# Perceiver block: the softmax sums of the two 16-head attentions taken in the same pass as the weighted values

## What was changed

The weights of `weighted` carry, in each strip of 32 columns, the values of two heads and, in the other two blocks of 8 columns, ones for these two heads, so that one pass gives numerators and sums. The tile `ones4` goes; the ones are written once into the empty blocks of `vm`. A strip's result is now 4 heads in two halves of columns: in one half heads 0 and 1 have their values and heads 2 and 3 of the block their sums, in the other half the reverse. ScalarE copies both halves of `O_ps` to SBUF with a factor of 0 or 1 for each partition (`halves`), VectorE adds the other half with the opposite factors, which sorts sums into `nd4[:, 0]` and numerators into `nd4[:, 1]`, takes the reciprocal of the sums, and moves it by 16 partitions within each 32 (`stream_shuffle`); GpSimd multiplies.

```diff
 # GpSimd
+            def divided(u, c):
+                b = (c - 3) % 2
+                pool.wait_ge(d_rs, u - 2)
+                nc.gpsimd.tensor_tensor(oT4[b][:, :], nd4[b][:, 1, :], rs4[b][:, :], ALU.mult).then_inc(d_on, 1)
...
+                if alive(k, c - 3):
+                    divided(u, c)
 # ScalarE, after the copies of q and k and before the second exponential
+                if alive(k, c - 2):
+                    act.wait_ge(d_o, u - 1)
+                    if alive(k, c - 4):
+                        act.wait_ge(d_on, u - 3)
+                    for i in range(2):
+                        ins = nc.scalar.activation(nd4[c % 2][:, i, :], O_ps[:, (1 - i) * P:(2 - i) * P], ID,
+                                                   scale=halves[:, 0:1])
+                    ins.then_inc(d_nd, 1)
 # VectorE
                 if alive(k, c - 2):
-
-                    dve.wait_ge(d_o, u - 1)
-                    if alive(k, c - 3):
-                        dve.wait_ge(d_ys, u - 2)
-                    v.reciprocal(rd4[c % 2][:, :], O_ps[:, P:2 * P]).then_inc(d_rden, 1)
-                    dve.wait_ge(d_rden, u - 1)
-                    v.tensor_tensor(oT4[c % 2][:, :], O_ps[:, 0:P], rd4[c % 2][:, :], MUL).then_inc(d_on, 1)
+                    dve.wait_ge(d_nd, u - 1)
+                    v.scalar_tensor_tensor(nd4[c % 2][:, :, :], O_ps[:, 0:2 * P].rearrange("p (h q) -> p h q", h=2),
+                                           halves[:, 1:2], nd4[c % 2][:, :, :], MUL, ADD).then_inc(d_sorted, 1)
+                    dve.wait_ge(d_sorted, u - 1)
+                    v.reciprocal(rd4[c % 2][:, :], nd4[c % 2][:, 0, :]).then_inc(d_rden, 1)
                 if alive(k, c - 4):
                     dve.wait_ge(d_upd, u - 3)
+                    if k is not None:
+                        dve.wait_ge(d_rden, u - 1)
                     tile = u - 4 - stage_of(k, c - 4) * TILES
                     v.bn_stats(stats[:, bass.ds(tile * 6, 6)], xt(tile))
+                if alive(k, c - 2):
+                    if k is None:
+                        dve.wait_ge(d_rden, u - 1)
+                    v.stream_shuffle(rs4[c % 2][:, :], rd4[c % 2][:, :], SWAP).then_inc(d_rs, 1)
 # TensorE
                 if alive(k, c - 3):
-                    pe.wait_ge(d_on, u - 2)
+                    pe.wait_ge(d_sorted, u - 2)
...
-                for part in range(2):
+                for half in range(2):
                     for b in range(2):
-                        for m in range(RH):
+                        for i in range(2):
                             for g in range(RG):
-                                j, h = g % 2 * RH + m, g // 2
+                                j, h, m = g % 2 * RH + 2 * half + i, g // 2, 2 * half + i
                                 strip = slice(g * RC, (g + 1) * RC)
                                 at = 2 * P * m + P * h + 2 * RC * b + RC * (g % 2)
-                                lhs = vm[s][0:keys, at:at + RC] if part == 0 else ones4[0:keys, m * RC:(m + 1) * RC]
-                                ins = mm(O_ps[strip, part * P + b * S:part * P + (b + 1) * S], lhs,
+                                ins = mm(O_ps[strip, half * P + b * S:half * P + (b + 1) * S], vm[s][0:keys, at:at + RC],
                                          probsT[s][0:keys, j // 2, b, j % 2, h * S:(h + 1) * S],
-                                         start=(part == 0 and b == 0 and m == 0), stop=(m == RH - 1),
-                                         skip_group_check=True)
+                                         start=(half == 0 and b == 0 and i == 0), stop=(i == 1), skip_group_check=True)
 # GpSimd, once before stage 4
-            nc.gpsimd.memset(ones4[:, :], 0.0).then_inc(d_ones, 1)
-            pool.wait_ge(d_ones, 3)
-            nc.gpsimd.memset(ones4[:, :].rearrange("p (h x) -> p h x", x=RC + HD)[:, :, 0:HD], 1.0).then_inc(d_ones, 1)
+            pool.wait_ge(d_ones, 2)
+            for s in range(2):
+                for m in range(RH):
+                    windows = vm[s][:, 2 * P * m:2 * P * (m + 1)].rearrange("p (w y) -> p w y", y=RC)
+                    at = HD * ((m + 2) % RH)
+                    nc.gpsimd.memset(windows[:, :, at:at + HD], 1.0).then_inc(d_ones, 1)
```

More of the change, by code:

```diff
@@ L48 @@
 RK = (G + 1) * E
+SWAP = list(range(RC // 2, RC)) + list(range(RC // 2))
 VAR_AT, POW_AT, ROW_AT, RT_AT, PICK_AT, RANK_AT, TABLE_AT, SEND_AT = 7, 8, 9, 10, 13, 14, 14, 15
@@ L116, in perceiver_kernel @@
         hm4 = sb("hm4", [P, RH])
-        ones4 = sb("ones4", [P, RH * (RC + HD)])
+        halves = sb("halves", [P, 2])
         bv4c = sb("bv4c", [P, 2])
@@ L241, in perceiver_kernel @@
         oT4 = pairs("oT4", [P, P])
-        rd4 = pairs("rd4", [P, P])
+        nd4 = pairs("nd4", [P, 2, P])
+        rd4, rs4 = pairs("rd4", [P, P]), pairs("rs4", [P, P])
         ysb = sb("ysb", [P, 4, C + E + RK])
@@ L312, in perceiver_kernel @@
         d_v, d_qm, d_scores, d_nmx, d_sub = sem("d_v"), sem("d_qm"), sem("d_scores"), sem("d_nmx"), sem("d_sub")
-        d_pT, d_pTs, d_o, d_rden, d_on = sem("d_pT"), sem("d_pTs"), sem("d_o"), sem("d_rden"), sem("d_on")
+        d_pT, d_pTs, d_o, d_on = sem("d_pT"), sem("d_pTs"), sem("d_o"), sem("d_on")
+        d_halves, d_nd, d_sorted, d_rden, d_rs = sem("d_halves"), sem("d_nd"), sem("d_sorted"), sem("d_rden"), sem("d_rs")
         d_y, d_xb, d_upd, d_ys, d_vp = sem("d_y"), sem("d_xb"), sem("d_upd"), sem("d_ys"), sem("d_vp")
@@ L797, in _ @@
             act.wait_ge(d_gtok, 2)
-            act.wait_ge(d_ones, 4)
+            act.wait_ge(d_ones, 2 + 2 * RH)
+            act.wait_ge(d_halves, 2)
             def exponential(u, c, k, r):
@@ L1169, in _ @@
             dve.wait_ge(stat_rstd, stat_early(2))
-            v.tensor_reduce(hm4[:, :], hm_sb[:, :].rearrange("p (r h) -> p h r", h=RH), AX_X, ADD)
+            link(v.tensor_reduce(hm4[:, :], hm_sb[:, :].rearrange("p (r h) -> p h r", h=RH), AX_X, ADD))
             dve.wait_ge(d_bvw, 1)
@@ L1185, in shifted @@
                 v.tensor_tensor(dst, scores, spread(top, keys), SUB).then_inc(d_sub, 1)
+            for i in range(2):
+                v.tensor_tensor(halves[:, i:i + 1], hm4[:, 2 * i:2 * i + 1], hm4[:, 2 * i + 1:2 * i + 2], ADD).then_inc(d_halves, 1)
             dve.wait_ge(f_tables, 7)
```

## What the kernel has to compute

```python
# stage 4: queries from x, keys and values from ctx (128 keys), 16 heads of 8
att = softmax(einsum('bhqd,bhkd->bhqk', Q, K) * 16 ** -0.5)
x = x + (einsum('bhqk,bhkd->bhqd', att, V) merged) @ Wo + bo
# stage 5: self attention over x with one global token in front (65 keys), 16 heads of 8
att = softmax(einsum('bhqd,bhkd->bhqk', q * 8 ** -0.5, k))
x = x + (einsum('bhqk,bhkd->bhqd', att, v) merged)[without the token] @ proj_w.T + proj_b
# stage 6: a router picks 2 of 8 experts for each row; gate, up and down products
```

## Baseline

| | us |
|---|---|
| median of 3 runs | 1051.56 (1049.25 to 1052.07) |
| the profiled execution | 1048.23 |
| its span in the trace | 1046.4 |
| busy in the span: TensorE (PE) | 879.2 (84%) |
| VectorE (DVE) | 738.0 (71%) |
| ScalarE (ACT) | 501.4 (48%) |
| GpSimd (POOL) | 489.0 (47%) |

### Profiler output for the unedited kernel

How to read it: one execution, slowest core, us unless ns; L and a number is a source line. 1 busy time by engine, 2 the same in 40 slices (tenths; PEclk the granted TensorE clock), 3 DMA queues, 4 the chain that set the end, 5 groups by cost and what they waited for, 6 DMA issues and landing times.

```text
span 1046.4 us, 39111 instructions
## 1 busy us (share of the span) xinstructions
PE 879.2 (84%) x15591; PEld 742.8 (71%) x15591; DVE 738.0 (71%) x1925; ACT 501.4 (48%) x1390; POOL 489.0 (47%) x643
## 2 busy tenths in 40 slices
PE   1689999869858987999999889999999972399990
PEld 1467777656635766899999788888988861299990
DVE  6879999767875447798888866558777656166664
ACT  1256666544424223555555445466667555144440
POOL 2756666631104042333333534344777547266661
PEclk9589999988959999999999999899999895599995
DMA  7000000008908200000000000000000001488866
GB/s 274 0 2 1 0 0 0 1 1 331 364 2 172 57 0 13 17 12 15 15 15 15 17 4 4 3 0 0 21 20 18 21 21 46 160 229 249 259 178 241
DMA packets 37494, 73.21 MB, mean 70 GB/s; under 512 B 9222, under 2 KB 22911, under 8 KB 37160
## 3 DMA queue, kind: packets, MB, share of 16 engines
q1 hardware_dynamic: 32872, 63.70, 19.7%
q0 software_dynamic: 4544, 8.47, 2.3%
HBM read 43.45 MB, written 33.29 MB: 73 GB/s over the span
## 4 chain that ended last, share of the span: by engine, by line
PE 31%; issue 28%; POOL 22%; DVE 12%; DMA 2%; ACT 2%; POOLq 1%; SPq 0%; DVEq 0%; ACTq 0%
POOL ys L703 6%; POOL xs L650 4%; PE bank L1590 3%; PE quad L1545 3%; PE quad L1447 3%; PE bank L1605 3%; POOL x_sb L685 2%; PE bank L1538 2%; DVE big L1022 2%; POOL x_sb L669 2%; PE bank L1419 2%; PE quad L1568 2%; POOL xn L664 2%; PE quad L1450 2%; POOL rstd L552 1%
## 5 line engine op out<-in xcount | busy, mean ns | idle before, releaser
L676 POOL TENSOR_TENSOR qm<-xT,hm 128x512 f32<-128x512 f32 x64 | 66.6, 1040 | 226.3 <-ACT xT L866 126.1
L1280 DVE TENSOR_REDUCE sm<-quad 128x8 f32<-128x1024 f32 (+1 forms) x128 | 117.1, 956 | 73.7 <-PE quad L1568 73.7
L804 ACT ACTIVATE probsT<-bank 128x512 f32<-128x512 f32 (+1 forms) x256 | 145.8, 595 | 18.5 <-PE bank L1605 18.2
L1605 PE MATMUL bank<-id_sb,big 128*128 128x128 f32 (+1 forms) x1024 | 148.7, 279 | 0.2 <-ACT probsT L804 0.2
L1605 PEld LDWEIGHTS bank<-id_sb,big 128*128 128x128 f32 (+1 forms) x1024 | 118.4, 143 | 3.2 <-issue 0.9
L1185 DVE TENSOR_TENSOR big<-quad,sm 128x1024 f32<-128x1024 f32 (+1 forms) x128 | 116.5, 951 | 0.0
L703 POOL DMA_INDIRECT ys<-ysl,ys_row x78 | 76.5, 980 | 49.8 <-issue 33.1
L1289 DVE RECIPROCAL rd<-bank 128x128 f32<-128x128 f32 x64 | 61.0, 953 | 43.6 <-ACT ysb L844 43.1
L552 POOL TENSOR_TENSOR rstd<-st_v,neg_half 128x8 f32<-128x8 f32 (+1 forms) x12 | 30.4, 2532 | 119.1 <-DVE st_v L939 119.1
L1590 PE MATMUL bank<-probsT,ones 128*32 128x64 f32 (+1 forms) x4096 | 72.9, 220 | 11.2 <-issue 11.2
L1333 DVE SCALAR_TENSOR_TENSOR big<-quad,ctx_sb,big 128x256 f32<-128x256 f32 x78 | 37.7, 484 | 59.0 <-ACT big L902 59.0
(11 more groups left out here) (273 smaller groups left out, 2112.3 us busy)
## 6 DMA issues: line engine op xcount, KB each, us to landing
xs<-rowbuf SPq DMA_DIRECT2D x34, 520.0 KB, 6.7
ctx_sb<-wpack SPq DMA_DIRECT2D x39, 450.0 KB
xr<-xs SPq DMA_DIRECT2D x39, 130.0 KB
ctx_sb<-in_ctx SPq DMA_DIRECT2D x4, 768.0 KB, 8.3
ctxT_s<-in_ctxT SPq DMA_DIRECT2D x32, 96.0 KB, 1.9
x_sb<-in_x SPq DMA_DIRECT2D x4, 512.0 KB, 6.9
ctx_sb<-up_bias SPq DMA_DIRECT2D x4, 512.0 KB, 7.7
feat_T<-ys SPq DMA_DIRECT2D x4, 512.0 KB, 6.6
```

The lines of the kernel that those rows point to most:

```text
L676: nc.gpsimd.tensor_tensor(qm[s][:, :, :, :], xT[s][:, 256:384].rearrange("p (b q) -> p b q", b=2).unsqueeze(2).to_broadcast([P, 2, RH, S]) ...
L804: nc.scalar.activation(pT[(c - 1) % 2][0:keys, r * 512:(r + 1) * 512], T_ps[r % 2][0:keys, :], EXP).then_inc(d_pTs, 1)
L1280: v.tensor_reduce(top, scores, AX_X, MAX).then_inc(d_nmx, 1)
L1605: ins = nc.tensor.transpose(T_ps[r % 2][0:keys, m * P:(m + 1) * P], logits[:, m, :], ident_ap)
```

## Expected

The prediction took TensorE to bound both stages, with VectorE becoming stage 4's bound after the change. Savings of 6 + 4 + 7 + 6 = 23 us gave 1028 us, range 1006 to 1047.

## Timing with the edit

New time over old: 0.9903, so faster.

The changed kernel takes 1042.27 us (median of 5 runs, 1038.9 to 1043.0) against 1051.56 before: a ratio of 0.9903, interval 0.9877 to 0.9929. The profiled execution's span fell from 1046.4 to 1040.5 us.

A forecast was written before the change was run, and what follows sets the result against it.

The forecast's parts named there:

- the loop of stage 4: Stage 4: VectorE needs 6.4 us and becomes the bound; 0.2 us saved in each of some 30 turns, 6 us.
- the router turns: Stage 5: ScalarE did the router's rows in the shadow of the removed pass; 22 turns gain 0.3 us each, 7 us.
- the issue gaps: TensorE: the removed matmuls also had unexplained issue gaps; half the instructions should return about 6 us.
- the turns without router rows: Stage 5: two ScalarE copies before the second exponential leave about half of 0.95 us; 0.45 over ten turns, 4 us.
- The pass is worth about 60 us to TensorE alone: Both stages: one of two 64-matmul passes goes, about 0.95 us a turn; over 62 turns some 60 us, not attainable.
- the base of 5.9: Stage 4: VectorE's busy time before the change, 5.9 us of a turn of about 6.6 us.
- the 0.1 us set down for waits: Stage 4: some 0.1 us a turn for two more waits of VectorE on its own results.
- Slower if the shuffle costs 0.95 us: Stage 4 turn rises to 7.1 us, 15 us more; stage 5 gains only issue gaps: 1061 us; chance of slower 0.09.

## Looking back

### Why the prediction was right in direction and too large

The forecast was 23 us faster, 1028 us; measured were 9.3 us, 1042.27 (ratio 0.9903, 0.9877 to 0.9929). The main cause of the small gain is the place of GpSimd's new multiply. It stood behind GpSimd's scatters, powers and its work on the next tile, and TensorE, with everything behind it, waited for it. With the multiply moved to the front of GpSimd's turn and nothing else changed the kernel took 1017.59 us, ratio 0.9689 (0.9646 to 0.9733): this order cost about 22 us, the two ratios' difference times 1050 us.

That move alone makes the gain 33 us, ten more than the forecast, so the forecast's other terms do not add up either. Of the stretches that it priced highest, the loop of stage 4 gained nothing (6 us forecast) and the router turns lost 5 us (7 us of gain forecast). The changed kernel is faster because of its opening, its change of stages and its last turns, 5.7, 4.1 and 3.8 us, for which the forecast had only the issue gaps and the turns without router rows (6 and 4 us): the right direction is in part luck.

- *The pass is worth about 60 us to TensorE alone.* Borne out: the kernel before with three quarters of the second pass left out, and its work put nowhere, took 994.91 us, some 55 us less than the 1050.63 beside it (ratio 0.9483).
- *In stage 4 VectorE becomes the bound; 6.6 us a turn falls to 6.4, 6 us in all.* The bound is right, the gain is not: the loop took 6.67 us a turn before and 6.68 after. VectorE was busy 6.0 us of a turn before (53.98 of 60 us, times 6.67) and 6.4 after (57.53 of 60, times 6.68), so the added work, 0.4 us, was sized right. But the base of 5.9 was 0.1 too low, and the 0.1 us set down for waits became nearly 0.28: 0.24 ahead of `bn_stats` and 0.03 ahead of the reciprocal, time in which VectorE does nothing. With the multiply put back on VectorE, 0.29 us more work, the turn rose to 7.08; with the shuffle left out it fell to 6.53. With three quarters of the pass left out and nothing added the turn was 6.11, so VectorE's new work took back all of some 12 us in this loop. `bn_stats` itself does not need the reciprocals; no run puts that wait behind it.
- *In router turns ScalarE is the next bound, and each is 0.3 us shorter.* This is the step that failed. The 25 turns of stage 5 ahead of its last five grew from 181.6 to 186.6 us, +0.2 a turn for -0.3 forecast. With the multiply first they took 166.6 us, 0.6 a turn less than before, with ScalarE's work unchanged, so ScalarE was not the bound. (Its 4.7 us were also set beside a turn of 6.6 us; these turns took about 7.0.) The forecast had no term for GpSimd at all, neither for the multiply's time nor for its place in GpSimd's order, though GpSimd was already busy 41.73 of 60 us in these turns. A scatter turn in the trace of the changed kernel shows the loop: reciprocals ready at 743.82 us, multiply at 746.56, TensorE's product at 747.06, ScalarE's copy of q at 748.26, GpSimd's next `qm` (the queries masked for each head) at 748.61.
- The Trainium skill, "GPSIMD Engine Reference", section "4.1 Engine selection", advises VectorE for elementwise work, with GpSimd about 2 times slower for two inputs. The trace agrees in direction: 0.456 us on GpSimd against 0.291 on VectorE for the same 128x128 multiply. But that 0.17 us is not what was lost; VectorE being full, leaving the multiply on GpSimd and putting it first was the faster of the two (1017.59 against 1025.14 us).
- *Turns without router rows gain 0.45 us.* Right in size: 6.19 us (a turn without an issue gap) became 5.70, but after the change only three turns had that length, for the ten forecast.
- *Fewer matmuls return about 6 us of issue gaps.* The gaps went: TensorE's 14.4 us of issue waits at the weighted sums are gone. How much of it reached the time is not shown. The four opening turns of stage 4, 7.7 to 8.3 us each before, gave 5.7 us here, of which such gaps of TensorE were at most 2.8, and 1.8 to 3.2 in the three other runs without the pass.
- *Slower if the shuffle costs 0.95 us.* It cost 0.298, as estimated from the multiply's 0.29.
- *Not foreseen:* the power of the variances at the end of stage 4, 4.17 us on GpSimd, cost TensorE one wait of 1.8 us before; with the multiply behind it TensorE stood 6.39 us. Here the move to the front helped little (54.3 to 52.6 us over that stretch), since the power then delays GpSimd's `qm` for the next turn.

### What to carry to other kernels

When a step of a chain moves to an engine that is half idle, price its place in that engine's order and not only its duration: list what stands ahead of it in each kind of turn, and when its input comes. An engine with 50% of busy time over the span can still close a loop in one stage, and the remedy may cost nothing: issue the step that others wait for first, and the work on the next tile behind it. And before giving a full engine's relief to a nearly full neighbour, compare their turns with the neighbour's waits for its own results, and what stands behind each wait, counted in.

### What the runs showed of the hardware

A wait of VectorE for its own last result costs little by itself; what stands behind it in the engine's order can cost more. The reciprocal, behind a wait for the add, began 0.03 us after the add's end, and the multiply put back on VectorE as much after the shuffle's. `bn_stats`, behind a wait for the reciprocal, began 0.24 us after its end, with the register operation for its addresses (0.09 us) in that gap. The shuffle, with no wait, began 0.08 us before the end of `bn_stats` (466.91 against 466.69 + 0.30). The Trainium skill, "VectorE: DVE Perf Modes", section "The DRAIN you can't avoid", says that a semaphore between chained operations costs nothing extra. These rows differ from it by some 0.1 us for a bare wait, and the measurement decides.

After a stop TensorE came back at a lower clock. While it waited for GpSimd at the end of stage 4 it did nothing in 582 to 587 us of the changed kernel's span, and in the 5 us that followed the clock was still low (second row); in 594 to 599 us it is full again (third row):

```profile
582.00:587.00 5.00, 0.00 (x0) 0.00 (x0) 4.56 (x4) 0.23 (x1) 4.84 (x3) 0.74 0.01 2
588.00:593.00 5.00, 5.00 (x38) 4.50 (x42) 1.58 (x5) 3.18 (x10) 2.38 (x5) 0.68 0.00 0
594.00:599.00 5.00, 4.62 (x86) 3.96 (x78) 4.96 (x6) 3.69 (x12) 2.12 (x4) 1.00 0.02 5
```

A mean of 0.68 over a stretch is a mix of the two levels, 1.2 and 2.4 GHz. The same two matmuls of the output product took 0.80 us at 587.99 and 0.39 at full clock. So this wait cost more than its length; how much of the changed kernel's time went that way was not measured by itself. In the turns with scatters the clock averaged 0.94 (740 to 800 us), with 0.51 in 755 to 762 us, against 1.00 in that window before and with the multiply first. It is not what made the turn read above 7.27 us long: from 741.34 to 748.61 us the clock was 1.00.
